# A graph-attention kernel in which TensorE gathers one row slot in every chunk, by one-hot tiles for spans of 7 nodes, instead of one slot in every second chunk by tiles for single nodes

### What is the reference?

```python
h = max(layernorm(x), 0)
hn = (h @ W_node.T).reshape(nodes, 4, 32)
e = (edge_attr @ W_edge.T).reshape(edges, 4, 32)
att = sum(concat([hn[src], hn[dst], e]) * a, axis=-1)
att = where(att > 0, att, 0.2 * att)
m = maximum(segment_max(att, dst), 0)
ex = exp(att - m[dst])
deg = segment_sum(1, dst)
denom = segment_sum(ex, dst) + (edges - deg) * exp(-m)
out = x + segment_sum((ex / denom[dst]) * hn[src], dst)
```

### What was edited?

Chunks 3 to 123 each have a lifted slot: slot 24 in every fourth chunk (the one without an `own` slot), slot 23 in the others. The id is split into the first node of its span of 7 and the place within it, both for all chunks at once before the loop. One tile of 14 x 128 comparisons against every seventh node id picks the span; 14 x 3 parts x 924 columns (in matmuls of 512 and 412) bring all 7 rows of it to PSUM; VectorE multiplies by a mask of 7 and sums over the 7 into `rows`. Tiles have two buffers: in chunk t TensorE spreads the ids for chunk t+2 and lifts the rows of chunk t+1, and VectorE makes the tile for chunk t+2.

```diff
-PIECES = ((0, 25), (25, 50), (50, 74), (74, 98))
-BLOCK = 13
+SPAN = 7
...
+        def has_lift(t):
+            return not (isinstance(t, int) and (t < ROUND_OF - 1 or t >= T - 1))
+
+        def lift_slot(r):
+            return LIFT if r else CHUNK - 1
...
 # GpSimd, gather_chunk
-                for c in range(CUT if last else CHUNK if own_of(t, r) is None else LIFT if has_lift(t, b) else CHUNK - 1):
+                for c in range(CUT if last else lift_slot(r) if has_lift(t) else CHUNK if own_of(t, r) is None else CHUNK - 1):
...
 # TensorE
-            def lift_part(t, b, i, bank):
-                pe.wait_ge(hot_made, 2 * t + i + 1)
-                first, end = PIECES[2 * b + i]
-                for k in range(first, end):
+            def spread_after_next(t, r, turn):
+                if r == ROUND_OF - 2:
+                    pe.wait_ge(lift_in, 16 * (turn + 2))
+                if isinstance(t, int) and t == 1:
+                    pe.wait_ge(lift_in, 16)
+                at_least(pe, hot_made, t - 1)
+                pe.matmul(lift_spread_at, ones[0:1, :], lift_row[0:1, (r + 2) % ROUND_OF, :], start=True, stop=True).then_inc(lift_spread, 1)
+
+            def lift_next(t, b):
+                pe.wait_ge(hot_made, t - 1)
+                at_least(pe, chosen_ready, t - 2)
+                for g in range(SPANS):
                     for a in range(3):
-                        last = pe.matmul(lifted_at[bank], one_hot[:, i, k - first, :], parted[:, k, a, :], start=(k == 0 and a == 0), stop=(k == KT - 1 and a == 2))
+                        for lo in range(0, SPAN * W, BANK):
+                            hi = min(lo + BANK, SPAN * W)
+                            last = pe.matmul(spans_at[:, lo:hi], one_hot[:, 1 - b, g, :], parted[:, g, a, lo:hi], start=(g == 0 and a == 0), stop=(g == SPANS - 1 and a == 2))
                 last.then_inc(hot_used, 1)
...
 # ScalarE, weigh_fetch_empty
-                if b == 0 and not (isinstance(t, int) and (t < 2 or t > 2 * LIFTS)):
-                    act.wait_ge(hot_used, 2 * t)
-                    act.activation(rows[:, 1, LIFT, :], lifted_at[1 - r // 2], ACT.Copy).then_inc(lift_taken, 1)
...
 # VectorE, at the start of a chunk
+                if has_lift(t):
+                    dve.tensor_copy(lift_now[:, :], lift_mask[:, bass.ds(t, 1), :].rearrange("p o k -> p (o k)")).then_inc(masked, 1)
+                    dve.wait_ge(masked, t - 2)
+                    dve.wait_ge(hot_used, t - 2)
+                    dve.tensor_tensor(chosen[:, :, :], spans_at.rearrange("p (k w) -> p k w", k=SPAN), lift_now[:, :, None].to_broadcast([P, SPAN, W]), ALU.mult).then_inc(chosen_ready, 1)
...
 # after the scan of the target scores, before the sum with the edge scores
+                if has_lift(t):
+                    dve.wait_ge(chosen_ready, t - 2)
+                    dve.tensor_reduce(rows[:, b, lift_slot(r), :], chosen[:, :, :].rearrange("p k w -> p w k"), AX_X, ALU.add).then_inc(lifted, 1)
...
 # after that sum
-                if not (isinstance(t, int) and t >= 2 * LIFTS):
-                    if b == 0:
-                        dve.wait_ge(lift_spread, before + 1)
-                    for i, (first, end) in enumerate(PIECES[2 * b:2 * b + 2]):
-                        at_least(dve, hot_used, 2 * t + i - 1)
-                        dve.tensor_tensor(one_hot[:, i, 0:end - first, :], lift_spread_at[:, None, :].to_broadcast([P, end - first, P]),
-                                          node_id[:, first:end, None].to_broadcast([P, end - first, P]), ALU.is_equal).then_inc(hot_made, 1)
...
 # after the memsets that follow the exponents' inputs, before the wait for exps_ready
+                if not (isinstance(t, int) and (t < 1 or t > T - 4)):
+                    dve.wait_ge(lift_spread, t)
+                    dve.tensor_tensor(one_hot[:, b, :, :], lift_spread_at[:, None, :].to_broadcast([P, SPANS, P]),
+                                      node_id[:, 0:KT:SPAN, None].to_broadcast([P, SPANS, P]), ALU.is_equal).then_inc(hot_made, 1)
```

More of the change, by code:

```diff
@@ L70, in gnn_kernel @@
     ROW_BYTES = 4 * W
-    LIFTS = (T - 3) // 2
-    assert T % ROUND_OF == 1 and 2 * HALF == P and OWN <= P
+    SPANS = KT // SPAN
+    LISTS = ROUNDS * ROUND_OF
+    assert T % ROUND_OF == 1 and 2 * HALF == P and LISTS <= P
     assert E == QP * QT * PIECE and RUN == T * CHUNK and T % 2 == 1 and N == KT * P and KT % (2 * GROUP) == 0
@@ L82, in gnn_kernel @@
     own_ids = nc.dram_tensor("own_ids", (OWN, P), I32).ap()
-    lift_ids = nc.dram_tensor("lift_ids", (LIFTS + 1, P), F32).ap()
+    lift_ids = nc.dram_tensor("lift_ids", (LISTS, P), F32).ap()
     table_v = table.rearrange("(p k) w -> p k w", p=P)
@@ L173, in gnn_kernel @@
         own_t = sb("own_t", [OWN, P], I32)
-        lift_f = sb("lift_f", [P, LIFTS + 1])
-        lift_t = sb("lift_t", [LIFTS + 1, P])
-        lift_row = sb("lift_row", [1, 2, P])
+        lift_f = sb("lift_f", [P, LISTS])
+        lift_first = sb("lift_first", [P, LISTS])
+        lift_off = sb("lift_off", [P, LISTS])
+        lift_mask = sb("lift_mask", [P, LISTS, SPAN])
+        lift_now = sb("lift_now", [P, SPAN])
+        lift_t = sb("lift_t", [LISTS, P])
+        lift_row = sb("lift_row", [1, ROUND_OF, P])
         own = sb("own", [P, OWN_A_ROUND, W])
@@ L209, in gnn_kernel @@
         PARTED = KT * 3 * W // 2
-        parted = arena[:, 0:PARTED].bitcast(BF16).rearrange("p (k a w) -> p k a w", k=KT, a=3)
-        one_hot = arena[:, PARTED:ARENA].bitcast(BF16).rearrange("p (b k e) -> p b k e", b=2, e=P)
-        staged_rows = ((0, 26, fade_flat), (26, 52, sums_flat), (52, 77, rows[:, 1, :, :].rearrange("p c w -> p (c w)")), (77, KT, dump_flat))
+        HOT = SPANS * P // 2
+        parted = arena[:, 0:PARTED].bitcast(BF16).rearrange("p (g a n) -> p g a n", g=SPANS, a=3)
+        one_hot = arena[:, PARTED:PARTED + 2 * HOT].bitcast(BF16).rearrange("p (b g e) -> p b g e", b=2, e=P)
+        chosen = arena[:, PARTED + 2 * HOT:PARTED + 2 * HOT + SPAN * W].rearrange("p (k w) -> p k w", k=SPAN)
+        staged_rows = ((0, 3, fade_flat), (3, 6, sums_flat), (6, 9, rows[:, 1, :, :].rearrange("p c w -> p (c w)")), (9, 11, arena[:, PARTED:ARENA]), (11, SPANS, dump_flat))
         src_all = feat_c[:, :, :, :].rearrange("p b i e -> p (b i e)").bitcast(I32)[:, 0:RUN]
@@ L241, in gnn_kernel @@
         SCORES = 128
-        lifted_at = (banks[:, 4, 0:W], banks[:, 6, 0:W])
-        lift_spread_at = banks[:, 5, 0:P]
+        BANK = 512
+        spans_at = banks[:, 4:6, :].rearrange("p a n -> p (a n)")[:, 0:SPAN * W]
+        lift_spread_at = banks[:, 6, 0:P]
         assert H2 * HW * SLOTS <= 4 * 512 and H * CHUNK <= SCORES
@@ L254, in gnn_kernel @@
         cleared, spread_a, vectors, weights_ready = sem("cleared"), sem("spread_a"), sem("vectors"), sem("weights_ready")
-        x_in = [sem(f"x_in{g}") for g in range(NG)]
+        x_in = [sem(f"x_in{i}") for i in range(8)]
         shifted, held, halved = sem("shifted"), sem("held"), sem("halved")
@@ L278, in gnn_kernel @@
             sem("src_all_in"), sem("own_picked"), sem("own_turned"), sem("own_scaled"), sem("own_out"), sem("own_sp_in"), sem("own_act_in"))
-        stage_in, stage_end_in, lift_in, lift_spread = sem("stage_in"), sem("stage_end_in"), pair("lift_in"), sem("lift_spread")
-        hot_made, hot_used, lift_taken = sem("hot_made"), sem("hot_used"), sem("lift_taken")
+        stage_in, stage_end_in, lift_in, lift_spread = sem("stage_in"), sem("stage_end_in"), sem("lift_in"), sem("lift_spread")
+        hot_made, hot_used, masked, chosen_ready, lifted, lift_step = sem("hot_made"), sem("hot_used"), sem("masked"), sem("chosen_ready"), sem("lifted"), sem("lift_step")
         own_in, queue_past = [pair(f"own_in{j}_") for j in range(OWN_A_ROUND)], sem("queue_past")
@@ L326, in gnn_kernel, with x_of @@
         assert NG % 2 == 0
+        def x_of(g):
+            return (g, 16) if g < 6 else (6 + (g - 6) // 4, 16 * 4)
         def slots_of(t):
@@ L342, in gathered @@
         def gathered(t, r, turn):
-            even = 2 * CHUNK - 1
             if r % 2:
                 return LIFT * (2 * turn + (r + 1) // 2) + 1
[L348 to L355, removed]
+            if isinstance(t, int) and t == 0:
+                return CHUNK
+            both = LIFT + CHUNK - 1
+            return both * turn + (2 * CHUNK if r else 2 * CHUNK - LIFT + (1 if isinstance(t, int) and t == T - 1 else 0))
+        def has_lift(t):
+            return not (isinstance(t, int) and (t < ROUND_OF - 1 or t >= T - 1))
+        def lift_slot(r):
+            return LIFT if r else CHUNK - 1
         def places(at, size):
@@ L396, in _ @@
             for g in range(NG):
-                sp.dma_start(x_all[g % 2][:, g // 2 * GROUP * D:(g // 2 + 1) * GROUP * D], x_v[:, g * GROUP * D:(g + 1) * GROUP * D]).then_inc(x_in[g], 16)
```

(68 more changed lines are left out.)

### What did one profiled run look like?

One profiled execution on the slowest core, in us unless ns is written; L12 is line 12 of the kernel. 1 busy time (PEld: TensorE's weight loads), 2 busy tenths in 40 slices (PEclk: granted clock), 3 DMA queues, 4 the chain that ended last, 5 costly groups with the idle time before them and its releaser, 6 DMA issues.

```text
span 4155.3 us, 81173 instructions
## 1 busy us (share of the span) xinstructions
PE 2146.4 (52%) x21634; PEld 2093.1 (50%) x21634; DVE 3272.8 (79%) x3965; ACT 1314.9 (32%) x988; POOL 3106.5 (75%) x3282
## 2 busy tenths in 40 slices
PE   4206556555655555556555655565555555655410
PEld 4206556555555555555554655565555555655310
DVE  7358888888788878888888888878887888888753
ACT  3203323333333333323332333333333333333320
POOL 6777777777777777777777777777777777777757
PEclk7556666666666666666666666666666666666655
DMA  7614545444544444545454544454445454545445
GB/s 207 207 23 142 151 137 156 143 150 140 154 142 150 143 150 142 148 136 159 142 151 135 158 142 145 141 158 143 146 142 155 139 149 139 159 138 155 133 126 145
DMA packets 244560, 604.83 MB, mean 146 GB/s; under 512 B 128364, under 2 KB 153158, under 8 KB 226950
## 3 DMA queue, kind: packets, MB, share of 16 engines
q1 hardware_dynamic: 126322, 378.12, 26.0%
q0 software_dynamic: 106208, 220.78, 22.8%
q10 hardware_dynamic: 11700, 3.09, 0.5%
HBM read 364.03 MB, written 237.65 MB: 145 GB/s over the span
## 4 chain that ended last, share of the span: by engine, by line
POOL 53%; issue 21%; DVE 14%; DMA 7%; PE 3%; ACT 2%; SPq 1%; ACTq 0%; POOLq 0%; DVEq 0%
POOL rows L532 50%; DVE banks L1098 5%; DVE sums L1003 4%; DMA rows<-table,src_c 4%; DMA src_c<-in_src 2%; POOL seeds L535 2%; POOL dump L532 1%; ACT fade_w L772 1%; PE banks L669 1%; PE banks L628 1%; DMA dump<-running,last_idx 1%; DVE arena L1047 1%; DVE arena L923 1%; PE banks L621 1%; ACTq L755 0%
## 5 line engine op out<-in xcount | busy, mean ns | idle before, releaser
L532 POOL DMA_INDIRECT rows<-table,src_c x2972 | 2811.9, 946 | 911.0 <-issue 895.1
L678 PE MATMUL banks<-arena 128*128 128x132 bf16 x17934 | 1319.8, 247 | 587.7 <-DVE arena L1047 587.7
L678 PEld LDWEIGHTS banks<-arena 128*128 128x128 bf16 x17934 | 1298.1, 112 | 611.2 <-DVE arena L1047 607.2
L669 PE MATMUL banks<-wscore,feat_c 128*128 128x8 f32 x3250 | 714.4, 362 | 1170.2 <-DVE banks L1098 1147.7
L669 PEld LDWEIGHTS banks<-wscore,feat_c 128*128 128x128 f32 x3250 | 702.8, 332 | 1192.4 <-DVE banks L1098 1077.4
L780 ACT ACTIVATE dump<-sums 128x3300 f32<-128x3300 f32 (+1 forms) x126 | 769.0, 6103 | 1402.2 <-DVE sums L1003 1402.2
L1003 DVE TENSOR_TENSOR_SCAN sums<-fade_w,banks 128x1716 f32<-128x1716 f32 (+1 forms) x252 | 932.7, 3701 | 8.8 <-DVE banks L1098 0.2
L1047 DVE TENSOR_TENSOR arena<-banks,node_id 128x3200 bf16<-128x3200 f32 x244 | 823.5, 3417 | 29.0 <-PE banks L688 29.0
L1098 DVE TENSOR_TENSOR banks<-rows,banks 128x1650 f32<-128x1650 f32 (+2 forms) x252 | 757.5, 3006 | 0.0
L772 ACT ACTIVATE fade_w<-fade 128x3432 f32<-128x3432 f32 (+1 forms) x126 | 383.7, 3046 | 81.3 <-DVE fade L1088 78.8
L764 ACT ACTIVATE expd<-expo 128x100 f32<-128x100 f32 (+1 forms) x126 | 36.0, 286 | 967.1 <-DVE expo L1079 967.0
(11 more groups left out here) (163 smaller groups left out, 1029.6 us busy)
## 6 DMA issues: line engine op xcount, KB each, us to landing
running<-dump SPq DMA_DIRECT2D x124, 1700.0 KB
feat_c<-in_feats SPq DMA_DIRECT2D x125, 832.0 KB
own<-table SPq DMA_DIRECT2D x6016, 0.5 KB
own<-table ACTq DMA_DIRECT2D x5760, 0.5 KB
rows<-table,src_c POOLq DMA_INDIRECT x2972, 3.5
rows<-in_x SPq DMA_DIRECT2D x21, 448.0 KB, 4.1
table<-arena SPq DMA_DIRECT2D x14, 462.0 KB, 5.8
out<-fade_w SPq DMA_DIRECT2D x14, 448.0 KB, 4.7
```

The lines of the kernel that those rows point to most:

```text
L532: return pool.indirect_dma_start(to, None, rows_of, bass.IndirectOffsetOnAxis(ap=idx, axis=0))
L669: last = pe.matmul(banks[:, 7, SCORES + i * 2 * H:SCORES + (i + 1) * 2 * H], feat_c[:, b, i, :], wscore[:, :, :].rearrange("p a h -> p (a ...
L678: last = pe.matmul(lifted_at[bank], one_hot[:, i, k - first, :], parted[:, k, a, :], start=(k == 0 and a == 0), stop=(k == KT - 1 and a == 2))
```

### How long did it take before?

| | |
|---|---|
| median of 3 runs | 4158.83 us (4157.6 to 4159.58) |
| the profiled execution | 4157.36 us |
| its span | 4155.3 us |
| mean granted TensorE clock | 0.66 |
| PE busy | 2146.4 us (52%) |
| DVE busy | 3272.8 us (79%) |
| ACT busy | 1314.9 us (32%) |
| POOL busy | 3106.5 us (75%) |
| chain that ended last | POOL 53%, issue 21%, DVE 14%, DMA 7%, PE 3% |

### What was predicted before the run?

It took GpSimd's stream of gathers to bound the loop: 4158.8 us less 75 for 60 fewer gathers and 7 for an earlier start gives 4077 us. It predicted 4078 us, 8 in 10 between 4066 and 4108.

### Faster or slower?

The kernel now needs 1.8% less time.

The changed kernel takes 4085.08 us (median; 4082.39 to 4087.34), the kernel before 4158.82 us: 73.7 us less, ratio 0.9823, 95% interval 0.9806 to 0.984. Predicted were 4078 us and a range of 4066 to 4108. The profiled execution took 4086.06 us, its span is 4084.3 us.

The account below looks back on a forecast made before the run.

Parts of the forecast that it names:

- The bound: GpSimd's stream of row gathers bounds the loop: 1.253 us a gather, 29.7 us a chunk, where VectorE needs only 26.4 us.
- the main term: In GpSimd's loop, 60 fewer gathers, 2912 in the program, take 75 us off the path.
- The second term: VectorE makes no tiles in chunk 0, so chunk 2's gathers, waiting for chunk 0, start about 7 us earlier.
- What had to hide: VectorE's work at about 24 us and TensorE's at about 25 us a chunk stay below GpSimd's 29.1 us.
- The risk: TensorE's lift grows to 38,808 columns; with the clock at 0.50 throughout it takes 32.3 us; slower given 0.10.
- The price of a TensorE above the pace: TensorE at some 39 us a chunk becomes the bound, 9 us over in 120 chunks: about 5250 us.

### Why was the prediction right, and the one term that failed?

**The bound and the main term: right.** The prediction took GpSimd's gathers as the pace of the loop, 1.253 us each whatever the other engines do, and counted 60 fewer (2912 for 2972), 75 us. That is the cause of the measured 73.7 us. With the 60 gathers put back beside all the new work the kernel took 4157.8 us, the old time; the kernel before without those 60 gathers (their rows left stale), old tiles and all, took 4084.1 us, the new time. GpSimd's busy and idle time together fell by 72.9 us. The remaining 1.5 us between 75.2 and 73.7 us is less than the scatter of the runs (4082.4 to 4087.3 us). The load of the DMA engines is not the pace: gathers start 1.25 us apart where these engines are busy all the time and where their share is 0.17.

The Trainium skill ("DMA: Bandwidth & Descriptors", section "SWDGE vs HWDGE vs iDMA") says that for DMAs issued from GpSimd a core of that engine computes the descriptors in software. The traces agree in that each gather holds GpSimd for 946 or 947 ns on average, whether VectorE is busy for 3028 or 3273 us and TensorE for 2142 or 3084 us. That it is this computing that fills the time no run here shows.

**The second term: wrong.** The prediction had chunk 2's gathers wait for VectorE's chunk 0, which no longer makes two tiles, and so start 7 us earlier. VectorE's chunk 0 did end its products 6.9 us earlier (319.74 us for 326.62), but GpSimd was at chunk 1's 24 gathers until 329.8 us in both kernels, as the seeds had kept it until 299.8 us; chunk 2's first gather is at 329.82 us after and 329.81 us before. With two such tiles put back into chunk 0 the time stayed at 4084.9 us and that gather moved by 0.4 us. Without this term the sum is 4083.6 us, 1.5 us from the measured time; with it the sum was 4077 us and the forecast 4078 us, 7 us too low, and the stated range of 4066 to 4108 us was wide enough to hold the miss. The mistake was to take the dependence on ids, which is real, for the wait that ends last, without asking what the queue of GpSimd itself holds at that time.

**What had to hide: hid.** VectorE's new work was put at a tile of 1.9 us, a product and a sum of 1.0 to 1.7 us each; they measured 2.01, 1.12 and 1.82 us, so the sum was a little undersized. With 6.8 us of tiles gone it makes by estimate 24.7 us a chunk (26.4 - 6.8 + 2.0 + 1.1 + 1.8 + 0.2 for the copy of the mask), below 29.1.

TensorE was put at 18.7 us for the lift and 25 us for the burst; the burst begun at 2010 us took 18.3 and 25 us, and the lifts of the other bursts read 17.9 to 19.6 us. The risk was that the granted clock stays at 0.50. In that burst it did so through the scores and some 3.5 us of the lift, not the 5 us of the prediction, and then was at 1.00. The 5 us had been read from one burst of the kernel before; the next one there, begun at 2054.59 us, had a mean of 0.85 from 2057 to 2059 us already. With 3.5 us the same working gives 17.9 us, so the rest of the lift took 0.4 us more than its columns at 2.4 GHz, and two small errors partly cancelled.

The price of a TensorE above the pace was right: with the lift done twice, which makes TensorE busy some 38.2 us a chunk, the kernel took 5177.7 us, and the prediction's working gives 5167 us for that (4158.8 + 120 x 8.4; its 5250 us were for 39 us a chunk). A clock that stays at 0.50 through a lift was seen in no burst read.

### What carries over to other kernels?

Find the engine whose queue hardly ever waits (here nearly every gap between two gathers is the same 0.30 us), count its instructions, and value a change by how many of them it takes away; the other engines' work counts only up to that pace. Before pricing an earlier start, look at what the bounding engine's own queue holds then. And look for the next bound before removing more: the first 60 gathers gave 1.2 us each, but one more in each of 121 chunks gave 0.8 us each, as ScalarE's queue, full of row fetches, then delays the exponents, by what the waits show.

### What did the runs show of the hardware that was not expected?

TensorE's clock fell while the profile shows the engine busy. With the lift done twice there is no idle time of TensorE in the chunk shown here, and still the granted clock drops to 0.50, just after the scores (26 matmuls of 8 columns in 2.96 us); the five chunks behind it show the same fall within about 1 us of the end of their scores. Windows of that kernel (length; busy PE, PEld, DVE, ACT, POOL; PEclk, DMA share, GB/s):

```profile
2035.00:2036.00 1.00, 1.00 (x11) 1.00 (x10) 1.00 (x2) 0.00 (x0) 0.69 (x2) 1.00 0.16 32
2036.00:2037.00 1.00, 1.00 (x6) 0.54 (x6) 1.00 (x2) 0.00 (x0) 0.70 (x2) 0.69 0.19 40
2037.00:2038.00 1.00, 1.00 (x4) 0.37 (x3) 0.66 (x5) 0.00 (x0) 0.73 (x1) 0.50 0.31 69
2038.00:2039.00 1.00, 1.00 (x4) 0.45 (x3) 0.84 (x4) 0.00 (x0) 0.94 (x1) 0.50 0.32 69
2039.00:2040.00 1.00, 1.00 (x5) 0.40 (x3) 0.93 (x7) 0.18 (x1) 0.72 (x1) 0.60 0.29 65
2040.00:2041.00 1.00, 1.00 (x7) 0.49 (x5) 1.00 (x1) 0.25 (x2) 0.69 (x2) 1.00 0.13 32
```

The wide matmuls of 2037 to 2039 us run at 1.2 GHz: four of them touch a microsecond, where seven do once the clock is at 1.00. The four windows below 1.00 lack 0.31 + 0.50 + 0.50 + 0.40 of a microsecond at full clock, 1.7 us together. By estimate that is why this chunk took 37.9 us and not the 36.1 us of a clock that never falls. The changed kernel has such a fall too: after 3.3 us of idle time it began the scores at 2096.80 us at 1.00 and was at 0.50 from 2099 us on, some 2 us into matmuls that follow each other without a gap. The Trainium skill ("TensorE: Matmul & The Clock Gate", section "What's actually happening") ties the clock to how busy the array has been and names an idle stretch as what brings it back to 1.2 GHz. The rise in the course of each lift agrees with it. This fall came without an idle stretch in the profile, whose ends of matmuls are modelled: an engine busy for 1.00 us in each microsecond there need not have a granted clock of 1.00. Whether the scores are what brings the fall was not tested by a run.
